# Splitting the GpSimd product of the scan states with C into two halves of two channel tiles

## The chip, the cores and the metric

The kernel runs on one core of a Trainium2 chip. The metric is the device time of one execution in microseconds (us). Five engines work side by side and meet only through semaphores: TensorE (PE in the profile, its weight loads are PEld), VectorE (DVE), ScalarE (ACT), GpSimd (POOL) and SyncE (SP), which only issues DMAs here.

## What is computed

The model is a Mamba block followed by attention and a mixture of experts. The change touches the selective scan of the Mamba block alone:

```
dA = exp(d_t[..., None] * A)
dBu = (d_t * u_t)[..., None] * B_t[:, None, :]
h = dA * h + dBu
y = einsum('bdn,bn->bd', h, C_t)
```

There are 2 batches, 2048 positions in time, 512 channels and 64 states. For each of the 64 states n the kernel scans h over time for all channels, multiplies h by C of that state, and sums the products over the states into y. Everything is float32.

## The kernel before, in words

The scan is one block of the program for each batch b (lines 752 to 942). A chunk c is 512 positions (CH = 4 chunks), and in a chunk the program walks over the NS = 64 states. One *step* k = c * 64 + n is one state of one chunk, so a batch has 256 steps and the program 512. The 512 channels are ND = 4 tiles m of 128 partitions. A half f is HB = 2 channel tiles, and NU = 2 halves make the four tiles. Most buffers exist twice, and q = n mod 2 chooses one.

In a step the engines do the following.

- ACT: `scale_b` (line 848, four activations) prepares what PE needs to spread B over the channels (`dBT`, `dg`); `decay` (line 856, four activations) writes `dA[q]`; `save_last` (line 862) keeps the last column of the states for the next chunk. `scale_b` of step k waits for the B products of step k - 2.
- PE: `b_products` (lines 802 and 804) writes the two PSUM buffers `dBu[0]` and `dBu[1]`, one for each half. There is one of each, so half f of step k + 1 waits until DVE has scanned half f of step k (`s_scan`). `accumulate` (line 812) adds `hc` of one step into `yT` in PSUM by 16 transposes against the identity. The order on PE is `b_products(k + 1)`, then `accumulate(k - 1)`, then `b_products(k + 2)`, and so on.
- DVE: `step` (line 936) runs four scans into `hst[q]`. Ahead of the first it waits for `s_hc` (POOL has finished with `hst[q]` of step k - 2), then `s_last`, then, for each half, `s_dBu`, and for each tile `s_dA`.
- POOL: line 916 multiplies `hst[w]` by the broadcast row of C, `cbc[r]`, into `hc[w]`, one operation of 128x2048 for each step. It waits for the C row (`s_cb`), for `accumulate(k - 2)` (`s_acc`), and for all four scans of the step (`s_scan`).
- SP: line 781 loads two rows of C at a time into `cbc[0]` or `cbc[1]`, when POOL has finished with the rows that lay there.

The semaphores start at a head start (`FREE_...`, line 771), so that the first steps find their buffers free. The order of the work on each engine is written out by hand as below, and loops over the states are hardware loops with two steps in a pass (four on POOL and SP).

Of the kernel before, what the change touches and what calls it, by code (L numbers as in the profile page):

```python
# [14 lines left out]
P = 128  # L15
F32 = mybir.dt.float32
BF16 = mybir.dt.bfloat16
ALU = mybir.AluOpType
# [4 lines left out]
BANK = 512  # L23
# [21 lines left out]
def adaln_mamba_moe(nc, t, out, dbg=None):  # L45
# [3 lines left out]
    ND = DI // P  # L49
    NS = t["A_log"].shape[1]  # L50
# [11 lines left out]
    TPC = BANK // P  # L62
# [4 lines left out]
    with ExitStack() as whole:  # L67
# [12 lines left out]
        def sb(ctx, name, shape, dt=F32):  # L80
            return ctx.enter_context(nc.sbuf_tensor(name, shape, dt))
# [12 lines left out]
        ident = sb(whole, "ident", [P, P])  # L94
# [407 lines left out]
        for b in range(B):  # L502
            lo = b * NT
            with ExitStack() as seq:
# [247 lines left out]
                with ExitStack() as ph:  # L752
                    HB = 2
                    NU = ND // HB
                    RN = 2
# [4 lines left out]
                    hst = [sb(ph, f"hst{b}_{q}", [P, ND, BANK]) for q in range(2)]  # L760
                    hc = [sb(ph, f"hc{b}_{q}", [P, ND, BANK]) for q in range(2)]
                    cbc = [sb(ph, f"cbc{b}_{r}", [P, RN, BANK]) for r in range(2)]
# [3 lines left out]
                    yT = psum(ph, f"yT{b}", [P, TPC, DI])  # L766
# [1 line left out]
                        sem(f"z{b}_{n}") for n in ("dbt", "dBu", "dA", "scan", "last", "hc", "acc", "keep", "init"))  # L768
                    s_cb = [sem(f"z{b}_cb{r}") for r in range(2)]
                    BEHIND = 2  # L770
                    FREE_SCAN, FREE_DBU, FREE_LAST, FREE_ACC, FREE_HC = ND * BEHIND, NU * BEHIND, BEHIND, BEHIND, 2 * RN
                    block = ph.enter_context(nc.Block())

                    @block.sync
                    def _(sp):
                        for c in range(CH):
                            with sp.Fori(0, NS - 2 * RN + 1, 2 * RN) as n:
                                for r in range(2):
                                    k = c * NS + n + r * RN
                                    sp.wait_ge(s_hc, k - RN + FREE_HC)  # L780
                                    sp.dma_start(cbc[r][:], c_dram[b, ds(n + r * RN, RN), c * BANK:(c + 1) * BANK]
                                                 .partition_broadcast(P)).then_inc(s_cb[r], 16)

                    @block.tensor
                    def _(pe):
                        pe.sem_inc(s_dBu, FREE_DBU)
                        pe.sem_inc(s_acc, FREE_ACC)

                        def b_products(c, n, q, first=False):

                            k = c * NS + n
                            pe.wait_ge(s_dbt, k + 1)
                            for f in range(NU):
                                if not first:
                                    pe.wait_ge(s_scan, k * ND - ND + (f + 1) * HB + FREE_SCAN)
                                for j in range(HB):
                                    m = f * HB + j
                                    for i in range(TPC):
                                        dst = dBu[f][:, j, i * P:(i + 1) * P]
                                        cols = slice(m * P, (m + 1) * P)  # L800
                                        if i < NC:
                                            last = nc.tensor.transpose(dst, dBT[q][:, i, cols], ident[:])  # L802
                                        else:
                                            last = nc.tensor.matmul(dst, duT[:, c * TPC + i, cols], dg[q][:, i - NC, :],  # L804
                                                                    start=True, stop=True)
                                last.then_inc(s_dBu, 1)

                        def accumulate(k, q, first=False, final=False):
                            pe.wait_ge(s_hc, k + 1 + FREE_HC)
                            for i in range(TPC):  # L810
                                for m in range(ND):
                                    last = nc.tensor.matmul(yT[:, i, m * P:(m + 1) * P], hc[q][:, m, i * P:(i + 1) * P],  # L812
                                                            ident[:], is_transpose=True,
                                                            start=first and m == 0, stop=final and m == ND - 1)
                            last.then_inc(s_acc, 1)

                        b_products(0, 0, 0, first=True)
                        for c in range(CH):
                            k = c * NS
                            b_products(c, 1, 1)  # L820
                            if c:
                                accumulate(k - 1, 1, final=True)
                            b_products(c, 2, 0)
                            if c:
                                pe.wait_ge(s_keep, c)
                            accumulate(k, 0, first=True)
                            with pe.Fori(2, NS - 3, 2) as n:
                                for q in range(2):
                                    b_products(c, n + (q + 1), 1 - q)
                                    accumulate(k + n + (q - 1), 1 - q)  # L830
                            b_products(c, NS - 1, 1)
                            accumulate(k + NS - 3, 1)
                            if c + 1 < CH:
                                b_products(c + 1, 0, 0)
                            accumulate(k + NS - 2, 0)
                        accumulate(CH * NS - 1, 1, final=True)

                    @block.scalar
                    def _(act):
# [24 lines left out]

                        def keep_y(c):

                            act.wait_ge(s_acc, c * NS + NS + FREE_ACC)
                            for i in range(TPC):
                                last = nc.scalar.activation(duT[:, c * TPC + i, :], yT[:, i, :], ACT.Copy)
                            last.then_inc(s_keep, 1)  # L870
# [33 lines left out]
                    @block.gpsimd  # L904
                    def _(pool):
                        pool.sem_inc(s_hc, FREE_HC)
                        for c in range(CH):
                            with pool.Fori(0, NS - 2 * RN + 1, 2 * RN) as n:
                                for r in range(2):
                                    for w in range(RN):  # L910
                                        k = c * NS + n + (r * RN + w)
                                        if w == 0:
                                            pool.wait_ge(s_cb[r], (c * NS + n) * (16 // (2 * RN)) + 16)
                                        pool.wait_ge(s_acc, k + 1 - 2 + FREE_ACC)
                                        pool.wait_ge(s_scan, k * ND + ND + FREE_SCAN)
                                        nc.gpsimd.tensor_tensor(hc[w][:], hst[w][:],  # L916
                                                                cbc[r][:, w, :].unsqueeze(1)
                                                                .to_broadcast([P, ND, BANK]), ALU.mult).then_inc(s_hc, 1)

                    @block.vector  # L920
                    def _(dve):
                        dve.sem_inc(s_scan, FREE_SCAN)
                        nc.vector.memset(hlast[:], 0.0).then_inc(s_init, 1)
                        dve.wait_ge(s_init, 1)

                        def step(c, n, q):

                            k = c * NS + n
                            dve.wait_ge(s_hc, k + 1 - 2 + FREE_HC)
                            dve.wait_ge(s_last, k + 1 - 2 + FREE_LAST)  # L930
                            for m in range(ND):
                                f, j = divmod(m, HB)
                                if j == 0:
                                    dve.wait_ge(s_dBu, k * NU + f + 1 + FREE_DBU)
                                dve.wait_ge(s_dA, k * ND + m + 1)
                                nc.vector.tensor_tensor_scan(hst[q][:, m, :], dA[q][:, m, :], dBu[f][:, j, :],  # L936
                                                             hlast[:, m, ds(n, 1)], ALU.mult, ALU.add).then_inc(s_scan, 1)

                        for c in range(CH):
                            with dve.Fori(0, NS - 1, 2) as n:  # L940
                                for q in range(2):
                                    step(c, n + q, q)
# [590 lines left out]
```

## Time and profile before

| what | value |
|---|---|
| three runs | 4450.41, 4454.50 and 4452.13 us, median 4452.13 us |
| profiled execution | 4454.3 us, its span 4452.5 us |
| mean granted TensorE clock | 0.943 of full speed |
| busy share of the span | PE 87%, PEld 72%, DVE 77%, ACT 62%, POOL 56% |
| first and last scan of batch 0 | start at 227.22 us and 1489.09 us |
| first and last POOL product of the program | start at 232.1 us and 3039.1 us |

The span goes from the first to the last instruction of the trace. The share of an engine is an average over stages of different kinds; the scan of the two batches fills some 2,530 us of the span. In a row of the timeline the first number is the start, the second the duration, both in us, and the bracket at its end is the idle time before it with what the profile takes to have ended it.

### The profile page before, as it was taken

The page shows a single profiled execution, that of the slowest core. Times are in us where ns is not written, and L with a number is a line of the kernel's source. Part 1 is how long each engine was busy: PE and PEld are TensorE (multiplying, and loading weights), DVE is VectorE, ACT ScalarE, POOL GpSimd, SP SyncE. Part 2 cuts the span into 40 slices and gives each one's busy share as a digit, 9 for nine tenths or more (in the row PEclk, how much of TensorE's full clock was granted, in tenths as well). Part 3 has the DMA queues.
Part 4 walks back from the last instruction along what each step waited for, and adds up shares of the span by engine and source line. Part 5 has one row for each costly group of instructions (what it writes and reads, how often), then busy time and mean ns, then how long its engine had stood idle before and what let it go on. Part 6 is the DMA issues. An engine that isn't in the chain of part 4 may idle for free. (4 is left out here: it accounts for less than half of the span.)

```text
span 4452.5 us, 88652 instructions
## 1 busy us (share of the span) xinstructions
PE 3891.2 (87%) x25872; PEld 3218.8 (72%) x25872; DVE 3424.9 (77%) x3847; ACT 2771.6 (62%) x5623; POOL 2513.8 (56%) x746
## 2 busy tenths in 40 slices
PE   4699999999999855999999999998489988979999
PEld 2288988989898623899888898986355555446666
DVE  6799999999999576999999999994744444772222
ACT  3699999999999326999999999993200023021111
POOL 1189999999999421999999999993100000010000
PEclk7699999999999976999999999999589999969999
DMA  2022222222212201222222222222100000010000
GB/s 78 29 56 53 52 54 55 52 52 55 54 52 52 66 38 24 51 53 52 54 55 52 52 55 54 52 52 61 33 0 0 0 10 1 0 38 5 10 13 10
DMA packets 103829, 176.26 MB, mean 40 GB/s; under 512 B 9296, under 2 KB 31440, under 8 KB 102736
## 3 DMA queue, kind: packets, MB, share of 16 engines
q1 hardware_dynamic: 103760, 175.44, 15.5%
q8 instruction: 32, 0.52, 0.1%
q14 instruction: 37, 0.30, 0.0%
HBM read 161.78 MB, written 13.63 MB: 39 GB/s over the span
## 5 line engine op out<-in xcount | busy, mean ns | idle before, releaser
L936 DVE TENSOR_TENSOR_SCAN hst<-dA,hlast,dBu 128x512 f32<-128x512 f32 x2048 | 2451.0, 1261 | 84.6 <-ACT dA L856 56.9
L916 POOL TENSOR_TENSOR hc<-hst,cbc 128x2048 f32<-128x2048 f32 x512 | 2336.1, 4563 | 216.4 <-DVE hst L936 213.1
L856 ACT ACTIVATE dA<-xd,a_neg 128x512 f32<-128x512 f32 x2048 | 1304.7, 708 | 0.0
L804 PE MATMUL dBu<-dg,duT 128*128 128x128 f32 x8192 | 1251.6, 275 | 0.0
L804 PEld LDWEIGHTS dBu<-dg,duT 128*128 128x128 f32 x8192 | 1078.4, 192 | 0.0
L812 PE MATMUL yT<-ident,hc 128*128 128x128 f32 x8192 | 979.7, 273 | 8.7 <-POOL hc L916 8.7
L802 PE MATMUL dBu<-ident,dBT 128*128 128x128 f32 x4096 | 812.1, 280 | 170.2 <-DVE hst L936 156.6
L812 PEld LDWEIGHTS yT<-ident,hc 128*128 128x128 f32 x8192 | 912.8, 141 | 9.7 <-POOL hc L916 9.7
L848 ACT ACTIVATE dBT<-duT,bT 128x512 f32<-128x512 f32 x1024 | 684.5, 716 | 220.0 <-PE dBu L804 219.2
L802 PEld LDWEIGHTS dBu<-ident,dBT 128*128 128x128 f32 x4096 | 490.0, 141 | 268.4 <-DVE hst L936 256.3
L1489 DVE SCALAR_TENSOR_TENSOR hs<-psm,rw,hs 128x256 f32 x256 | 112.2, 480 | 324.2 <-PE psm L1451 324.1
L1121 PE MATMUL psq<-wq,q_nT 128*128 128x384 f32 x1024 | 338.2, 489 | 13.6 <-POOL q_nT L1103 13.6
L848 ACT ACTIVATE dg<-ident,bT 128x128 f32<-128x128 f32 x1024 | 347.7, 387 | 0.0
L1121 PEld LDWEIGHTS psq<-wq,q_nT 128*128 128x128 f32 x1024 | 193.3, 191 | 142.1 <-issue 16.0
L1472 ACT ACTIVATE inter<-psg 128x512 f32<-128x512 f32 x128 | 76.4, 597 | 330.6 <-PE psg L1440 330.6
L1502 POOL TENSOR_TENSOR resid<-resid,hs x8 | 18.8, 2350 | 442.7 <-DVE hs L1494 442.7
L1151 DVE SCALAR_TENSOR_TENSOR q_acc<-psq,rw,q_acc 128x384 f32<-128x384 f32 x224 | 138.5, 618 | 161.2 <-PE psq L1121 161.2
L1440 PE MATMUL psg<-n2T,w 128*128 x512 | 232.0, 599 | 13.1 <-ACTq L1465 13.1
L1451 PEld LDWEIGHTS psm<-w,inter 128*128 128x128 f32 x1024 | 194.6, 190 | 50.3 <-issue 26.8
L1451 PE MATMUL psm<-w,inter 128*128 128x256 f32 x1024 | 230.2, 379 | 0.0
L1162 ACT ACTIVATE qT<-q_pst 128x128 f32 x32 | 8.9, 278 | 324.4 <-PE q_pst L1111 324.4
L1103 POOL COPY q_nT<-n1T 128x256 f32 x32 | 12.8, 402 | 319.5 <-PE psq L1121 307.0
(192 smaller groups left out, 2783.4 us busy)
## 6 DMA issues: line engine op xcount, KB each, us to landing
cbc<-c_dram SPq DMA_DIRECT2D x256, 512.0 KB, 4.9
u_dram<-u SPq DMA_DIRECT2D x8, 1024.0 KB, 3.9
ur<-u_dram SPq DMA_DIRECT2D x8, 1024.0 KB, 6.8
resid<-in_x SPq DMA_DIRECT2D x8, 512.0 KB, 7.9
w<-in_w SPq DMA_DIRECT2D x4, 1024.0 KB, 9.0
out<-resid SPq DMA_DIRECT2D x8, 512.0 KB, 2.9
wq<-in_qkv SPq DMA_DIRECT2D x6, 512.0 KB, 7.4
wmod<-in_wmod SPq DMA_DIRECT2D x1, 1536.0 KB, 6.3
```

What stands on the lines that cost most here:

```text
L802: last = nc.tensor.transpose(dst, dBT[q][:, i, cols], ident[:])
L804: last = nc.tensor.matmul(dst, duT[:, c * TPC + i, cols], dg[q][:, i - NC, :], start=True, stop=True)
L812: last = nc.tensor.matmul(yT[:, i, m * P:(m + 1) * P], hc[q][:, m, i * P:(i + 1) * P], ident[:], is_transpose=True, start=first and m == 0 ...
L848: last = nc.scalar.activation(dst, src, ACT.Copy, scale=bT[:, c * TPC + i, ds(n, 1)])
L856: nc.scalar.activation(dA[q][:, m, :], xd[:, m, c * BANK:(c + 1) * BANK], ACT.Exp, scale=a_neg[:, m, ds(n, 1)]).then_inc(s_dA, 1)
L916: nc.gpsimd.tensor_tensor(hc[w][:], hst[w][:], cbc[r][:, w, :].unsqueeze(1) .to_broadcast([P, ND, BANK]), ALU.mult).then_inc(s_hc, 1)
L936: nc.vector.tensor_tensor_scan(hst[q][:, m, :], dA[q][:, m, :], dBu[f][:, j, :], hlast[:, m, ds(n, 1)], ALU.mult, ALU.add).then_inc(s_scan, 1)
L1121: last = nc.tensor.matmul(psq[:, e % RING, 0:QKV], nTb[p][:, k, :], wq[:, k, e, :], start=(k == 0), stop=(k == KC - 1))
L1151: nc.vector.scalar_tensor_tensor(out=acc[p][:], in0=psq[:, e % RING, 0:QKV], scalar=w_e, in1=acc[p][:], op0=ALU.mult, op1=ALU.add).then_in ...
L1440: last = nc.tensor.matmul(psg[:, e % 2, m, :], w1[:, k, e, m * P:(m + 1) * P], n2T[:, k, ds(c * BANK, BANK)], start=(k == 0), stop=(k == K ...
L1451: last = nc.tensor.matmul(psm[:, e % 2, i, :], inter[e % 2][:, m, i * P:(i + 1) * P], w2[:, m, e, :], start=(m == 0), stop=(m == KI - 1))
L1489: nc.vector.scalar_tensor_tensor(out=acc, in0=psm[:, e % 2, i, :], scalar=w_e, in1=acc, op0=ALU.mult, op1=ALU.add).then_inc(s_cb, 1)
```

## The change

POOL's product of a step becomes two operations of 128x1024, one for each half of the channel tiles. Each half waits for its own two scans and for its own half of `accumulate(k - 2)`. `accumulate` does its 16 transposes in two groups of eight, each with a wait and a semaphore increment of its own. DVE waits for POOL's half f ahead of the first scan of half f, where it waited for the whole product ahead of the step. SP and ACT wait for the same work as before, counted in halves.

```diff
-                    FREE_SCAN, FREE_DBU, FREE_LAST, FREE_ACC, FREE_HC = ND * BEHIND, NU * BEHIND, BEHIND, BEHIND, 2 * RN
+                    FREE_SCAN, FREE_DBU, FREE_LAST, FREE_ACC, FREE_HC = ND * BEHIND, NU * BEHIND, BEHIND, NU * BEHIND, 2 * RN * NU
...
-                                    sp.wait_ge(s_hc, k - RN + FREE_HC)
+                                    sp.wait_ge(s_hc, k * NU - RN * NU + FREE_HC)
...
                         def accumulate(k, q, first=False, final=False):
-                            pe.wait_ge(s_hc, k + 1 + FREE_HC)
-                            for i in range(TPC):
-                                for m in range(ND):
-                                    last = nc.tensor.matmul(yT[:, i, m * P:(m + 1) * P], hc[q][:, m, i * P:(i + 1) * P],
-                                                            ident[:], is_transpose=True,
-                                                            start=first and m == 0, stop=final and m == ND - 1)
-                            last.then_inc(s_acc, 1)
+                            for f in range(NU):
+                                pe.wait_ge(s_hc, k * NU + f + 1 + FREE_HC)
+                                for i in range(TPC):
+                                    for m in range(f * HB, (f + 1) * HB):
+                                        last = nc.tensor.matmul(yT[:, i, m * P:(m + 1) * P],
+                                                                hc[q][:, m, i * P:(i + 1) * P],
+                                                                ident[:], is_transpose=True,
+                                                                start=first and m == 0, stop=final and m == ND - 1)
+                                last.then_inc(s_acc, 1)
...
-                            act.wait_ge(s_acc, c * NS + NS + FREE_ACC)
+                            act.wait_ge(s_acc, (c * NS + NS) * NU + FREE_ACC)
...
-                                        pool.wait_ge(s_acc, k + 1 - 2 + FREE_ACC)
-                                        pool.wait_ge(s_scan, k * ND + ND + FREE_SCAN)
-                                        nc.gpsimd.tensor_tensor(hc[w][:], hst[w][:],
-                                                                cbc[r][:, w, :].unsqueeze(1)
-                                                                .to_broadcast([P, ND, BANK]), ALU.mult).then_inc(s_hc, 1)
+                                        for f in range(NU):
+                                            half = slice(f * HB, (f + 1) * HB)
+                                            pool.wait_ge(s_acc, k * NU - 2 * NU + f + 1 + FREE_ACC)
+                                            pool.wait_ge(s_scan, k * ND + (f + 1) * HB + FREE_SCAN)
+                                            nc.gpsimd.tensor_tensor(hc[w][:, half, :], hst[w][:, half, :],
+                                                                    cbc[r][:, w, :].unsqueeze(1)
+                                                                    .to_broadcast([P, HB, BANK]),
+                                                                    ALU.mult).then_inc(s_hc, 1)
...
-                            dve.wait_ge(s_hc, k + 1 - 2 + FREE_HC)
                             dve.wait_ge(s_last, k + 1 - 2 + FREE_LAST)
                             for m in range(ND):
                                 f, j = divmod(m, HB)
                                 if j == 0:
+                                    dve.wait_ge(s_hc, k * NU - 2 * NU + f + 1 + FREE_HC)
                                     dve.wait_ge(s_dBu, k * NU + f + 1 + FREE_DBU)
```

## Rows read from the trace of the kernel before

**Rows 1.** Busy time of each engine by stretch (start:end, length, busy, clock, DMA).

```profile
1000.00:1200.00 200.00, 187.26 (x1621) 179.48 (x1620) 193.97 (x163) 183.04 (x369) 184.80 (x42) 1.00 0.22 53
```

**Rows 2.** The page's groups: busy us, mean ns, idle before and releaser.

```profile
L936 DVE TENSOR_TENSOR_SCAN hst<-dA,hlast,dBu 128x512 f32<-128x512 f32 x2048 | 2451.0, 1261 | 84.6 <-ACT dA L856 56.9
L916 POOL TENSOR_TENSOR hc<-hst,cbc 128x2048 f32<-128x2048 f32 x512 | 2336.1, 4563 | 216.4 <-DVE hst L936 213.1
```

**Rows 3.** Timeline of DVE, the first steps of batch 0 and its last.

```profile
227.22 9.48 DVE L936 TENSOR_TENSOR_SCAN hst<-dA,hlast,dBu 128x512 f32<-128x512 f32 x8 [4.69 <-PE dBu L804]
237.05 9.50 DVE L936 TENSOR_TENSOR_SCAN hst<-dA,hlast,dBu 128x512 f32<-128x512 f32 x8 [0.36 <-POOL hc L916]
...
1485.55 4.80 DVE L936 TENSOR_TENSOR_SCAN hst<-dA,hlast,dBu 128x512 f32<-128x512 f32 x4 [0.32 <-PE dBu L804]
```

**Rows 4.** Timeline of one pass in the middle of batch 0, DVE and POOL.

```profile
1001.39 4.57 POOL L916 TENSOR_TENSOR hc<-hst,cbc 128x2048 f32<-128x2048 f32 x1 [0.31 <-DVE hst L936]
...
1001.53 9.66 DVE L936 TENSOR_TENSOR_SCAN hst<-dA,hlast,dBu 128x512 f32<-128x512 f32 x8 [0.21 <-ACT dA L856]
...
1005.07 1.25 DVE L936 TENSOR_TENSOR_SCAN hst<-dA,hlast,dBu 128x512 f32<-128x512 f32 x1
...
1006.39 1.28 DVE L936 TENSOR_TENSOR_SCAN hst<-dA,hlast,dBu 128x512 f32<-128x512 f32 x1
...
1006.40 4.57 POOL L916 TENSOR_TENSOR hc<-hst,cbc 128x2048 f32<-128x2048 f32 x1 [0.44 <-DVE hst L936]
...
1011.41 9.65 DVE L936 TENSOR_TENSOR_SCAN hst<-dA,hlast,dBu 128x512 f32<-128x512 f32 x8 [0.22 <-ACT dA L856]
```

**Rows 5.** Timeline of PE in the same pass.

```profile
1006.38 0.44 PE L802 MATMUL dBu<-ident,dBT 128*128 128x128 f32 x2 [0.38 <-DVE hst L936]
...
1007.31 0.61 PE L804 MATMUL dBu<-dg,duT 128*128 128x128 f32 x4
1007.76 1.91 PE L812 MATMUL yT<-ident,hc 128*128 128x128 f32 x16
1009.51 0.38 PE L802 MATMUL dBu<-ident,dBT 128*128 128x128 f32 x2
...
1010.39 0.61 PE L804 MATMUL dBu<-dg,duT 128*128 128x128 f32 x4
```

**Rows 6.** Timeline near 236 us: POOL's first two products, PE's dBu for step 2.

```profile
232.09 4.54 POOL L916 TENSOR_TENSOR hc<-hst,cbc 128x2048 f32<-128x2048 f32 x1 [13.41 <-DVE hst L936]
...
235.41 0.61 PE L804 MATMUL dBu<-dg,duT 128*128 128x128 f32 x4
...
236.77 4.57 POOL L916 TENSOR_TENSOR hc<-hst,cbc 128x2048 f32<-128x2048 f32 x1
```

**Rows 7.** Timeline: PE's first dBu half; a PE result and the DVE instruction behind it.

```profile
225.93 1.06 PE L804 MATMUL dBu<-dg,duT 128*128 128x128 f32 x4
...
4102.45 0.59 PE L1451 MATMUL psm<-w,inter 128*128 128x256 f32 x2
...
4103.28 0.88 DVE L1489 SCALAR_TENSOR_TENSOR hs<-psm,rw,hs 128x256 f32 x2 [0.85 <-PE psm L1451]
```

**Rows 8.** POOL's groups by form (count, busy us, mean ns, idle before).

```profile
L747 POOL TENSOR_TENSOR u<-u,xd 128x1024 f32<-128x1024 f32 x16 | 37.6, 2348 | 250.1 <-DVE xd L738 250.1
```

**Rows 9.** Timeline of POOL where one operation follows another at once.

```profile
57.25 8.80 POOL L420 TENSOR_TENSOR t_gsrc<-h,mod 128x4096 f32<-128x4096 f32 x1 [55.76 <-SPq L313]
66.14 8.80 POOL L424 TENSOR_TENSOR resid<-resid,t_gsrc 128x4096 f32<-128x4096 f32 x1
...
3589.74 0.30 POOL L1218 CAST ident_b<-ident 128x128 bf16<-128x128 f32 x1
3589.98 0.30 POOL L1225 COPY qs<-qT 128x128 f32 x1
```

**Rows 10.** Timeline of ACT behind PE's B products, the same pass.

```profile
1008.06 1.34 ACT L848 ACTIVATE dBT<-duT,bT 128x512 f32<-128x512 f32 x2 [0.53 <-PE dBu L804]
```

**Rows 11.** The loads of C: time from issue to landing.

```profile
DMA to landing us min/median/max: 4.6/4.9/8.4
```

**Rows 12.** Timeline of the end of the scan in batch 0 and in batch 1.

```profile
1490.43 4.51 POOL L916 TENSOR_TENSOR hc<-hst,cbc 128x2048 f32<-128x2048 f32 x1 [0.59 <-DVE hst L936]
1494.99 1.97 PE L812 MATMUL yT<-ident,hc 128*128 128x128 f32 x16 [3.14 <-POOL hc L916]
...
3043.68 3.50 PE L812 MATMUL yT<-ident,hc 128*128 128x128 f32 x16 [3.00 <-POOL hc L916]
```

## The prediction, made before the change was run

> **What bounds the kernel now.** I began with the busy shares by stretch, because the shares of the page are averages. Inside a scan DVE is busy 194.0 of 200 us, PE 187.3, POOL 184.8 and ACT 183.0 [rows 1]. No engine is far from full, so busy time alone names none, and what matters is the loop of waits that closes last. The page's groups give the pieces: a scan of 1261 ns, a POOL product of 4563 ns, and only 84.6 us of idle time before DVE's scans [rows 2].
>
> That idle time is smaller than the true slack, since consecutive scans overlap in the records. The eight scans of the first pass, which wait for nothing, take 9.48 us from first start to last end [rows 3]; seven pitches and one scan of 1.26 us give 1.17 us a scan, 4.70 us a step. The real step is longer: from 227.22 to 1485.55 us there are 255 steps [rows 3], 4.935 us each, 9.87 us for two. DVE alone would need 9.39.
>
> The timeline shows who takes the other 0.48 us. Follow step by step [rows 4]: a step's first scan starts at 1001.53, its last ends at 1005.07 + 1.25 = 1006.32 (4.79 us); POOL starts its product at 1006.40 (0.08); the product ends at 1010.97 (4.57); DVE starts the scans that overwrite this `hst` at 1011.41 (0.44). Sum 9.88 us, the period of two steps: with two buffers, scan and product of the same buffer must take turns. The odd step does the same: product from 1001.39 to 1005.96, scan at 1006.39, 0.43 later.
>
> A second loop is almost as long, and it doesn't go away. PE starts half 1 of `dBu` when the same scans end, at 1006.38 (0.06 after 1006.32), does `accumulate`, then half 0 of `dBu` for the next step but one, which ends at 1010.39 + 0.61 = 1011.00: 4.62 us without a gap [rows 5]. That is 0.03 us after POOL's product. Which of the two holds DVE? Step 2 separates them: PE's half was done at 235.41 + 0.61 = 236.02, POOL's first product at 232.09 + 4.54 = 236.63 [rows 6], and DVE started at 237.05 [rows 3], 0.42 us after POOL as ever. So it is POOL's release that counts, and 0.42 us is its usual lag; behind that wait DVE still has to go through the waits for `s_last`, `s_dBu` and `s_dA`. (The profile puts most of this idle time down to ACT's `dA` [rows 2, 4], the last wait in the list and long satisfied.)
>
> **The change part by part.** *DVE's wait for POOL.* Half 0 of `hst` is free when POOL's first half operation ends. This starts 0.08 us after the second scan of a step instead of the fourth, and is half as long. By the duration below it ends some 2.5 us before DVE wants the buffer, half 1 likewise. The POOL loop stops binding; what is late next is PE's `dBu`.
>
> *The PE loop, after the change:* scans of a step 4.80, to PE 0.06, PE 4.62, PE to DVE w. For w there are rows. PE's very first `dBu` half ended at 225.93 + 1.06 = 226.99 [rows 7] and DVE, which could wait only for it, began at 227.22: 0.23 us. In the expert stage a result of PE ended at 4102.45 + 0.59 = 4103.04 and DVE began at 4103.28: 0.24 us [rows 7]. The least lag behind PE in this stage is ACT's 0.13 us (PE's half 1 ends at 1007.31 + 0.61 = 1007.92, ACT begins at 1008.06) [rows 5, 10]; the most is 0.42, if DVE's lag is the same whoever releases it. I take 0.23, the same wait of the same code. Period of two steps: 4.80 + 0.06 + 4.62 + 0.23 = 9.71 us, against 9.87: 0.16 us saved for two steps. 127 pairs in each batch, 254 in all: 0.16 x 254 = 41 us. With 0.13 it is 0.26 x 254 = 66; with 0.42 the period is 9.90 and nothing is saved.
>
> TensorE's ends are modelled, which could spoil such small gaps. "Perfetto Trace Analysis" of the Trainium skill (the section on the life of a TensorE instruction) says the same: the end is computed from the instruction's size. An error common to all PE rows cancels in the sum above, as 4.62 and 0.23 lean on it with opposite signs.
>
> *POOL's own time.* 512 operations become 1024. 16 float32 products of 128x1024 took 2348 ns each [rows 8], so a step costs 2 x 2.348 = 4.70 us instead of 4.563, 0.13 more, plus the gap g behind each. POOL must stay under 9.71 / 2 = 4.86 a step, so g may be up to 0.08. From above: one product that waited for a product before it by semaphore started at 66.14, 0.09 after that ended at 66.05 [rows 9], and the second product of the scan started 0.14 after the first ended (236.77 against 236.63 [rows 6]), though there it waited for scans too. From below: a POOL copy with a wait in its loop, already satisfied, started at 3589.98, 0.06 before the end of the one ahead (3589.74 + 0.30) [rows 9]. The new halves are of that last kind when they are late, and when they are early they wait for DVE, which is harmless. I take g = 0 or less: 4.70, hidden behind 4.86, cost nothing. With g = 0.09 POOL would set 4.88 a step, 9.75 a pair, saving 0.12 x 254 = 30 us; with g = 0.12 it would be 4.94, no saving.
>
> There is a rule that speaks against this part. The row's 0.13 us is larger; by either, POOL stays under 4.86 without a gap.
>
> *PE.* The same 16 transposes in another order. The added wait and increment in their middle are covered: at the two joints of today, which have a wait each, PE goes on without a break (1007.76 to 1009.51 us is 16 pitches of 0.109) [rows 5]. Uncovered it would be perhaps 0.05 us for each step, on the binding loop: half of it counts, 13 us. *DVE's two added waits* (one net) lie ahead of a scan and behind a running one of 1.26 us: nothing, and half 0's stands ahead of `s_dBu`, not behind. Were they exposed, what queues behind is the scans, and so everything. *`s_acc` by halves:* `accumulate(k - 2)` runs 1.4 to 3.3 us after the start of scans k, so its first half ends about when the second scan does: no delay; the whole would have been late by 0.9 us. *The loads of C:* freed after half 1 as before. Available from release to use were 3 x 4.93 + 0.08 - 4.65 = 10.2 us, now 2 x 4.86 + 2.5 - 2.43 = 9.8. The slowest load lands in 8.4 [rows 11]. Covered. *ACT* now waits 0.53 us for PE at `scale_b` [rows 10] and follows.
>
> *The ends.* Behind the last scan comes a product of 4.51 us and 16 transposes of 1.97 [rows 12]. Now it is a half product of 2.35 and eight transposes (1.0), the other half done meanwhile: 3.1 us less in batch 0, and about 3.9 in batch 1, whose transposes took 3.50 [rows 12]. Together 7 us.
>
> **The sum.** 41 + 7 = 48 us from the profiled execution's 4454.3 gives 4406; that one is 2.2 us above the median of 4452.1, so against the median 4404. I say 4405 us, 1.1% faster.
>
> **The rivals.**
>
> *PE's release is as slow as POOL's (w = 0.42).* For: the two releases are 0.03 us apart, and a program can't be seen to wait for the earlier. Against: the two rows of 0.23. Only the ends are gained: 4452 - 7 = 4445, within 0.2%. Chance 0.11.
>
> *POOL becomes the bound, mildly.* g between 0.08 and 0.12: 4415 to 4445. For: the product of 4563 ns is 64 ns longer than a line through 2.348 us (1024 elements) and 8.80 us (4096) gives [rows 8, 9], so halves among scans may take 2.38. Against: the copy that overlapped. Chance 0.11, most of it still faster.
>
> *POOL becomes the bound, and the kernel slower.* The mechanism is its sequencer: if it goes through the waits of a half only when the half before has ended, as DVE spends 0.35 us on three waits, the gap is 0.15 to 0.2. It decides from 2.348 + g = 2.47, g = 0.12. At 0.2 a step is 5.10: + 0.16 x 508 - 7 = + 76, 4528 us; at 0.15, with halves of 2.38, 5.06: 4509. Against: rows 9, and that POOL starts 0.08 after a scan now, with three waits behind it. Chance 0.08.
>
> *No second loop binds, DVE does.* If PE's half 0 is ready earlier than its modelled end says, steps shrink to 4.70: 0.48 x 254 = 122, 4323 us. Against: 0.23 is measured from the same model, and PE's 4.62 us have no pause to give up. Chance 0.04.
>
> **How the numbers follow.** The forecast (PE loop, w 0.13 to 0.3, POOL hidden) has 0.66: 4379 to 4422. The three runs of before lie within 0.1%, so 0.2%, 9 us, is what can be told from no change. Range: from 4383 (w just above the least) to 4446 (only the ends gained); outside it the slow rival, the DVE floor and the forecast's last edge, under 2 in 10. Faster: 0.66 + 0.04 + 0.08 of POOL's mild case = 0.78. Same: 0.11 + 0.03 = 0.14. Slower 0.08.
>
> **What would show it.** Right: in mid-batch a period of 9.71 us for two steps; DVE's first scan 0.23 us after PE's half 0 and over 2 us after POOL's release; POOL halves of 2.35 us starting 0.08 after a scan, with idle time before each. Wrong: POOL's halves back to back and DVE waiting for `hc` (the bound moved to POOL); a gap inside PE's transposes; DVE 0.4 us behind PE.

## The result, and the profile after

The changed kernel takes 4431.97 us (median of 5 runs, 4431.14 to 4432.87) against 4452.18; the ratio is 0.9954, 95% interval 0.9940 to 0.9969. It is 0.46% faster, 20 us. Forecast were 47 us and 4405. The time lies in the stated range; the gain is less than half of the one forecast.

The page's groups of the kernel after (busy us, mean ns, idle before and its releaser) answer to [rows 2] and [rows 8]:

```profile
L941 DVE TENSOR_TENSOR_SCAN hst<-dA,hlast,dBu 128x512 f32<-128x512 f32 x2048 | 2428.2, 1258 | 90.8 <-POOL hc L920 55.2
L920 POOL TENSOR_TENSOR hc<-hst,cbc 128x1024 f32<-128x1024 f32 x1024 | 2410.6, 2370 | 121.2 <-DVE hst L941 72.2
```

POOL's busy time grew by 75 us (2410.6 against 2336.1), and it had 121 us of idle time left. The profile names POOL as what DVE waited for; the timeline shows that this is wrong. DVE, POOL and PE in the pass of the kernel after that answers to [rows 4, 5]:

```profile
1002.96 0.61 PE L804 MATMUL dBu<-dg,duT 128*128 128x128 f32 x4
...
1003.63 0.61 PE L804 MATMUL dBu<-dg,duT 128*128 128x128 f32 x4
1004.30 0.20 PEld L802 LDWEIGHTS dBu<-ident,dBT 128*128 128x128 f32 x2 [0.25 <-DVE hst L941]
...
1004.56 7.14 DVE L941 TENSOR_TENSOR_SCAN hst<-dA,hlast,dBu 128x512 f32<-128x512 f32 x6 [0.32 <-POOL hc L920]
...
1007.10 4.72 POOL L920 TENSOR_TENSOR hc<-hst,cbc 128x1024 f32<-128x1024 f32 x2 [0.20 <-DVE hst L941]
...
1012.00 2.38 POOL L920 TENSOR_TENSOR hc<-hst,cbc 128x1024 f32<-128x1024 f32 x1 [0.18 <-PE yT L813]
```

POOL starts half 0 of this step at 1007.10 and half 1 directly behind (4.72 us for both), so what DVE needs for its next scan of this buffer, at 1014.36, is free at 1009.47. The other neighbour is near: PE's half 0 of `dBu` ends at 1003.63 + 0.61 = 1004.24, and DVE starts 0.32 us later. The period is in DVE's own timeline. Passes from the first chunk of batch 0 and from its last:

```profile
250.73 9.48 DVE L941 TENSOR_TENSOR_SCAN hst<-dA,hlast,dBu 128x512 f32<-128x512 f32 x8 [0.29 <-ACT dA L858]
260.51 9.48 DVE L941 TENSOR_TENSOR_SCAN hst<-dA,hlast,dBu 128x512 f32<-128x512 f32 x8 [0.29 <-ACT dA L858]
...
1463.10 9.48 DVE L941 TENSOR_TENSOR_SCAN hst<-dA,hlast,dBu 128x512 f32<-128x512 f32 x8 [0.41 <-POOL hc L920]
1472.99 9.48 DVE L941 TENSOR_TENSOR_SCAN hst<-dA,hlast,dBu 128x512 f32<-128x512 f32 x8 [0.41 <-POOL hc L920]
```

Eight scans take 9.48 us without a break, then comes a gap, now once for two steps. The starts are 9.78 us apart in the first chunk of each batch, 9.89 in the last chunk of batch 0, and 9.80 in all others (as from 1004.56 to 1014.36 above). The kernel before had 9.85 in the first chunk and 9.87 to 9.88 later.

From the first scan to the start of step 255 that is 6.9 us less in batch 0 and 9.8 in batch 1. The ends answer to [rows 12]:

```profile
1480.43 4.67 POOL L920 TENSOR_TENSOR hc<-hst,cbc 128x1024 f32<-128x1024 f32 x2 [0.20 <-PE yT L813]
...
1485.16 1.09 PE L813 MATMUL yT<-ident,hc 128*128 128x128 f32 x8 [1.21 <-POOL hc L920]
...
3019.53 1.09 PE L813 MATMUL yT<-ident,hc 128*128 128x128 f32 x8 [1.23 <-POOL hc L920]
```

From the start of step 255 to ACT's first copy of `yT` it took 11.4 and 13.0 us before and 8.6 and 8.4 now: 7.4 us together, where 7 had been forecast. All told 24 us in the two scans; the spans differ by 22.3, so some 2 us are lost elsewhere.

### The profile page after: what moved, and what is told of

Read it like the earlier page. It is cut to its first block and busy times, and to the rows that moved or that the text cites. A ratio compares the mean times of both kernels' runs of the same rounds, so it can differ in the third digit from the quotient of the medians.

```text
span 4430.2 us, 91180 instructions
## 1 busy us (share of the span) xinstructions
PE 3892.0 (88%) x25872; PEld 3218.5 (73%) x25872; DVE 3404.0 (77%) x3847; ACT 2771.3 (63%) x5623; POOL 2587.8 (58%) x1258
## 5 line engine op out<-in xcount | busy, mean ns | idle before, releaser
L920 POOL TENSOR_TENSOR hc<-hst,cbc 128x1024 f32<-128x1024 f32 x1024 | 2410.6, 2370 | 121.2 <-DVE hst L941 72.2
```

Source lines behind the costliest of these rows:

```text
L920: nc.gpsimd.tensor_tensor(hc[w][:, half, :], hst[w][:, half, :], cbc[r][:, w, :].unsqueeze(1) .to_broadcast([P, HB, BANK]), ALU.mult).then ...
```

## The experiments

All were compared with the kernel before on the same chip. The first four ask who holds DVE, before and after.

**Half of PE's transposes left out, after and before.**

```diff
-                                for i in range(TPC):
+                                for i in range(TPC if first or final else TPC // 2):
```

> The changed kernel, with eight instead of 16 transposes in each accumulate but the first and the last of a chunk's sum (half of the columns of y are left out). Theory, PE loop: scan end, dBu half 1, accumulate, dBu half 0, scan is what holds DVE now; it gets 0.87 us shorter, the gap before DVE's scans goes, and DVE alone sets 9.39 to 9.45 us for two steps (9.77 to 9.89 now): about 4330 us. Rival, POOL: its half products with their gaps (2.57 + 2.33 us) are the bound: the period stays near 9.80, 4425 to 4432 us.

> The kernel before, with the same eight transposes left out of each accumulate. Theory: before the change the loop of scan and whole product (4.79 + 0.08 + 4.57 + 0.43 us) held DVE and PE's was 0.1 us short of it: the period stays 9.85 to 9.88, 4445 to 4452 us. Rival: PE's loop held DVE before too, and the time falls toward 4350 us.

After the change: 4327.8 us (ratio 0.9721, 0.9703 to 0.9738). Before it: 4453.9 (1.0003, 0.9993 to 1.0014). DVE in the first, and POOL in the second:

```profile
994.67 17.66 DVE L941 TENSOR_TENSOR_SCAN hst<-dA,hlast,dBu 128x512 f32<-128x512 f32 x15
```

```profile
1000.53 4.55 POOL L916 TENSOR_TENSOR hc<-hst,cbc 128x2048 f32<-128x2048 f32 x1 [0.37 <-DVE hst L936]
1005.47 4.56 POOL L916 TENSOR_TENSOR hc<-hst,cbc 128x2048 f32<-128x2048 f32 x1 [0.39 <-DVE hst L936]
```

The same cut is worth 104 us after the change and nothing before it. With it DVE's scans follow each other without a gap, and before the change the whole products still come every 4.94 us. So PE's loop binds after, the loop through POOL before, as forecast.

**POOL's halves over half of their columns, after.**

```diff
-nc.gpsimd.tensor_tensor(hc[w][:, half, :], hst[w][:, half, :],
+nc.gpsimd.tensor_tensor(hc[w][:, half, 0:BANK // 2], hst[w][:, half, 0:BANK // 2],
...
```

> The changed kernel, with each half product over 256 instead of 512 columns of its two tiles (half of the product is left out). Theory, PE loop: POOL's halves of 2.37 us aren't on the path; the period stays 9.77 to 9.89 and only the two ends give about 1 us each: 4428 to 4431 us. Rival, POOL is the bound: with halves of about 1.3 us the period falls to DVE's 9.4 and the time to about 4330 us.

4430.0 us (0.9950, 0.9932 to 0.9968). POOL's product fell from 2.37 to 1.28 us, its idle time rose to 1219 us, and the periods stayed 9.77, 9.80 and 9.89:

```profile
L920 POOL TENSOR_TENSOR hc<-hst,cbc 128x512 f32<-128x512 f32 x1024 | 1310.4, 1280 | 1218.7 <-DVE hst L941 892.4
```

POOL is off the path, and the rival that it had become the bound is out.

**Whole products, DVE's wait for POOL behind its other two.**

```diff
-                            dve.wait_ge(s_hc, k + 1 - 2 + FREE_HC)
...
                                     dve.wait_ge(s_dBu, k * NU + f + 1 + FREE_DBU)
+                                if m == 0:
+                                    dve.wait_ge(s_hc, k + 1 - 2 + FREE_HC)
```

> The kernel before with whole products, only DVE's wait for POOL moved behind its waits for s_last and s_dBu. Theory: most of the 0.43 us from the end of the product to the first scan is DVE's queue going through the waits and register operations behind that wait; moved to the end of the list it costs about 0.2 us less, the loop through POOL falls under PE's, and the period is PE's 9.77 to 9.89: 4430 to 4438 us, most of what the change brought, with nothing split. Rival: the lag is that of the release itself, or the split is needed: 4452 us.

4438.5 us (0.9971, 0.9959 to 0.9982): the order of DVE's waits alone brings 14 of the 20 us, at the upper edge of what was expected; the ends are worth the rest. PE's half 0 ended at 1005.46 and DVE began at 1005.80, with three register operations in DVE's queue between.

**One wait of DVE for both halves: ahead of `s_last`, or right ahead of `s_dBu`.** The first asked whether DVE's release by halves matters, the second came later.

```diff
+                            dve.wait_ge(s_hc, k * NU - 2 * NU + NU + FREE_HC)
                             dve.wait_ge(s_last, k + 1 - 2 + FREE_LAST)
...
-                                    dve.wait_ge(s_hc, k * NU - 2 * NU + f + 1 + FREE_HC)
```

> The changed kernel, but DVE waits once, ahead of a step, for both halves of the product of step k - 2. Theory: a buffer is free some 2.4 us before DVE wants it, with the whole as with the halves, so the halves of this release are worth nothing: 4430 to 4434 us. Rival: DVE's release by halves is what the gain came from: 4445 us or more.

The second, right ahead of `s_dBu`, differs from the changed kernel by this:

```diff
-                                    dve.wait_ge(s_hc, k * NU - 2 * NU + f + 1 + FREE_HC)
+                                    if f == 0:
+                                        dve.wait_ge(s_hc, k * NU - 2 * NU + NU + FREE_HC)
```

> The changed kernel, with a single wait for both halves of the product, right ahead of that for s_dBu at the start of the step, and none in the middle. Theory (the place beside s_dBu costs): 9.77 to 9.89 us, 4428 to 4434 us. Rival (the wait in the middle costs): 4405 to 4409 us.

4407.1 us (0.9899, 0.9884 to 0.9915) and 4406.9 (0.9896, 0.9880 to 0.9913). Neither expectation of the first was met: taking the halves out of this wait brings another 25 us, and the period is 9.70 and 9.73, in all chunks. The time forecast for the change is that of this kernel. The second contradicted my next theory, that the place beside `s_dBu` was the trouble.

**Half 0's wait ahead of `s_last`, half 1's left in the middle of the step.**

```diff
+                            dve.wait_ge(s_hc, k * NU - 2 * NU + 1 + FREE_HC)
                             dve.wait_ge(s_last, k + 1 - 2 + FREE_LAST)
...
-                                    dve.wait_ge(s_hc, k * NU - 2 * NU + f + 1 + FREE_HC)
+                                    if f:
+                                        dve.wait_ge(s_hc, k * NU - 2 * NU + f + 1 + FREE_HC)
```

> The changed kernel, with DVE's wait for half 0 of the product moved ahead of the one for s_last; half 1's stays beside s_dBu in the middle of the step. Theory: what cost 25 us is that the change put the wait for s_hc right beside the one for s_dBu on which DVE is held, so that the lag behind PE grew from 0.25 to 0.32 or 0.41 us; with it away from there the period is 9.70 to 9.73: 4405 to 4409 us, as with one wait for the whole. Rival: the added wait in the middle of the step is what costs: 4430 to 4434 us.

4432.4 us (0.9953, 0.9937 to 0.9969), no better than the changed kernel; this theory fell too. With the two runs before, its rival (the added wait in the middle costs) was still open. The list of DVE's instructions gave the next theory. DVE's queue (DVEq in the profile) holds, besides the scans, register operations (`FUSED_REGOPS`, `ALU_OP`) that compute the number for the next wait. In the changed kernel, the numbers for the waits for `s_hc` and `s_dBu` are the same (2k + 5 at half 0), so no register operation stands between these two waits: they are a pair. In this kernel `s_last` and `s_dBu` are such a pair, as the number 2k + 5 has been computed for `s_hc` ahead of them. In the two kernels of 4407 us a register operation stands between any two waits.

**A head start higher by one, and by two.** Nothing else is changed, nobody waits for other work; only the numbers differ, by 1 or 2, and so a register operation parts the pair of waits at the start of a step (by one), or both pairs (by two).

```diff
-... NU * BEHIND, 2 * RN * NU
+... NU * BEHIND, 2 * RN * NU + 1
```

> The changed kernel with one constant other: the head start of s_hc is 1 higher, for all who count it. No engine waits for anything else, but DVE's value for s_hc at the start of a step is then no longer the one for s_dBu, so a register operation comes between the two waits; in the middle of the step they stay a pair without one. Theory, pair at the start: where two waits stand directly one behind the other ahead of one queue instruction, the release of the second takes longer to act, by 0.07 us and more: 9.70 to 9.73 us, 4405 to 4409 us. Rival, middle: the pair or the added wait in the middle of the step costs: 4430 to 4434 us.

> The same with a head start 2 higher: a register operation then comes between the waits of both halves, one more in the queue than before. Theory, pair at the start: 4405 to 4409 us like the one above. If the middle pair costs: this one 4405 to 4409 us and the one above 4430. If the number of waits costs, whatever stands between them: both 4430 us or more.

4411.0 us (0.9908, 0.9891 to 0.9925) and 4409.6 (0.9907, 0.9891 to 0.9924), both with the periods 9.70 and 9.73. The second wait in the middle costs nothing, an added register operation ahead of the wait for `s_dBu` costs nothing, the pair at the start costs 21 us. The trace shows what a pair is. Line 939 is the wait for `s_dBu`; its instructions in DVE's queue over the whole execution, in the kernel after (the first row) and with the head start higher by one (the second):

```profile
L939 DVEq EVENT_SEMAPHORE  x1024: 21/21/21, 226.0 to 3013.6; - x171
```

```profile
L939 DVEq EVENT_SEMAPHORE  x512: 21/21/21, 228.5 to 2994.3; - x171
```

This `EVENT_SEMAPHORE` is an instruction for the wait alone. The kernel after has one for each of its 1024 halves; with the head start higher by one only the 512 in the middle of a step are left, which come while a scan is running; by two, and with a single wait, there is none. So the second wait of a pair gets a queue instruction of its own, and at the start of a step DVE is held on it. The start times agree. PE's last row of half 0 ends at 1004.24 in the kernel after, at 1008.38 + 0.61 = 1008.99 in the one with a single wait; these are the `EVENT_SEMAPHORE` and the register operation behind it (count, ns, first and last start), after:

```profile
L939 DVEq EVENT_SEMAPHORE  x1: 21/21/21, 1004.3 to 1004.3; - x1
L940 DVEq FUSED_REGOPS  x1: 53/53/53, 1004.4 to 1004.4; - x1
```

and with the single wait, where the register operation is the first behind PE's end and the scan starts at 1009.24:

```profile
L940 DVEq FUSED_REGOPS  x1: 53/53/53, 1009.0 to 1009.0; - x1
```

In narrow windows of the trace the two register operations start 0.11 and 0.04 us behind PE's end, and the scan 0.21 us behind each. The `EVENT_SEMAPHORE` starts 0.04 us behind PE's end, and the next instruction 0.07 us after it: that is the difference.

**`s_dBu` as the last wait of all.** In the changed kernel the wait for `s_dBu` goes behind that for `s_dA`.

```diff
-                                    dve.wait_ge(s_dBu, k * NU + f + 1 + FREE_DBU)
                                 dve.wait_ge(s_dA, k * ND + m + 1)
+                                if j == 0:
+                                    dve.wait_ge(s_dBu, k * NU + f + 1 + FREE_DBU)
```

> The changed kernel with DVE's wait for s_dBu moved behind its wait for s_dA. Theory: of the 0.32 to 0.41 us between PE's dBu and the scan, one register operation with its wait (about 0.1 us) lay behind that wait; the period falls to 9.67 to 9.79 us: 4404 to 4418 us. Rival: the lag is that of the release, not of DVE's queue: 4432 us.

4400.0 us (0.9884, 0.9869 to 0.9899), period 9.67 and 9.70: one register operation less between release and scan. The wait for `s_dBu` has an `EVENT_SEMAPHORE` here too, now directly behind the one for `s_dA`; PE's end to scan is 0.04 + 0.07 + 0.11 = 0.22 us. What this order would give without the pair was not run.

**POOL waits for the whole of `accumulate(k - 2)`.**

```diff
-                                            pool.wait_ge(s_acc, k * NU - 2 * NU + f + 1 + FREE_ACC)
+                                            if f == 0:
+                                                pool.wait_ge(s_acc, k * NU - NU + FREE_ACC)
```

> The changed kernel, with POOL waiting for the whole of accumulate(k - 2) ahead of half 0 of its product. POOL starts half 0 about 0.9 us later, but has over 2 us to spare before DVE wants the buffer; only the two ends lose some 0.8 us each: 4431 to 4435 us. Rival: POOL's halves then fall behind and DVE waits for them: 4445 us or more.

4435.4 us (0.9958, 0.9941 to 0.9975), the periods as in the changed kernel. So halves of `s_acc` are worth nothing in the steps here, and at most the ends: the 3.4 us more are not clear of the spread of its runs, 4430.6 to 4437.0.

**PE's order woven by halves, with half products and with whole ones.** In both the body of PE's loop becomes:

```
b_half(c, n + (q + 1), 1 - q, 1)
acc_half(k + n + (q - 1), 1 - q, 0)
b_half(c, n + (q + 2), q, 0)
acc_half(k + n + (q - 1), 1 - q, 1)
```

> The changed kernel with PE's order woven by halves: dBu half 1 of step k + 1, transposes of half 0 of step k - 1, dBu half 0 of step k + 2, transposes of half 1. Theory, PE loop: half 0 of dBu is ready about 0.7 us earlier after a scan, so DVE waits for nobody and sets 9.39 to 9.45 us for two steps: 4325 to 4340 us. Rival: PE's total of 4.46 us with its handovers, or POOL's halves (2.33 us each back to back, 4.66), hold the step at 4.8 or more: 4390 to 4430 us.

> The kernel before with whole products, with both cheaper edits: DVE's wait for POOL moved behind s_dBu, and PE's order woven by halves. Theory: PE's loop is out of the way and the loop of scan and whole product binds again, 4.79 + 0.08 + 4.57 + about 0.27 = 9.71 us: 4408 to 4414 us. It shows what the split of the product is worth once PE's loop is gone: the 75 us between this and the woven kernel with halves. Rival: the split product is worth nothing even then: both give the same time.

With halves 4323.6 us (0.9716, 0.9703 to 0.9730), 2.8% faster than before and the best kernel here. With whole products 4462.9 (1.0026, 1.0016 to 1.0037), slower than before, which I had not expected. Busy time of the first by stretch, as in [rows 1], and a product of the second:

```profile
1000.00:1200.00 200.00, 199.10 (x1703) 185.86 (x1702) 199.43 (x172) 191.52 (x387) 198.98 (x86) 1.00 0.25 57
```

```profile
1001.98 1.04 PE L812 MATMUL yT<-ident,hc 128*128 128x128 f32 x8
...
1003.18 4.56 POOL L934 TENSOR_TENSOR hc<-hst,cbc 128x2048 f32<-128x2048 f32 x1 [0.52 <-PE yT L812]
```

With halves DVE, POOL and PE are all full. With whole products the second eight transposes (from 1001.98, end 1003.02) now come behind the B products, and POOL, which needs both groups before it may overwrite `hc`, starts only then. So the split is worth 139 us with this order on PE. That there the halves of `s_acc` are what matters follows from these rows; no run took them out alone.

## Why the prediction fell short, point by point

- *The POOL loop binds before, and PE's is second.* Right, and shown: the cut of PE's work is worth nothing before and 104 us after, the cut of POOL's nothing after.
- *POOL's halves are hidden.* Right. They took 2.37 us, between the 2.348 taken and the 2.38 of the rival, and a half behind a late one starts 0.03 to 0.06 us before its end: g was below 0. The fixed cost that "GPSIMD Engine Reference" of the Trainium skill (§ 3.1) puts on each instruction shows as 2 x 2.370 - 4.563 = 0.18 us a step, and nobody waited for it.
- *The loads of C, ACT, the order of the transposes:* no cost, right. *The ends:* 7 us forecast, 7.4 measured.
- *"DVE's two added waits (one net) lie ahead of a scan and behind a running one of 1.26 us: nothing, and half 0's stands ahead of `s_dBu`, not behind."* This is the step that failed. The term of the sum that it left too small is PE's lag w, taken as 0.23 us from a wait that stood alone. By putting `s_hc` directly ahead of `s_dBu` with an equal number, the change gave the wait for `s_dBu` a queue instruction of its own, and w became 0.30 in the first chunks, 0.32 in most others, and 0.41 in the last chunk of batch 0. The periods 9.78, 9.80 and 9.89 follow from 9.48 (4.80 + 0.06 + 4.62, as in the sum) + w. Without the pair they are 9.70 and 9.73, against the 9.71 of the sum, and the time is 4407 to 4411, against 4405. So the added wait is satisfied long before, and yet not free: DVE isn't scanning when PE's release comes, and the instruction that the pair brings lies behind that release. For half 1's wait, behind a running scan, the price of nothing was right.
- *The row of 0.23* was read from the first chunk of the kernel before. There, as in the first chunk of each kernel here, the last register operation ahead of the scan takes 0.08 us with its wait, and 0.11 later on; so the lag of a wait that stands alone is 0.23 there and 0.25 elsewhere.
- *The rival of w = 0.42* was right in size for one of the eight chunks, but not in its reason: a release by PE acts after 0.04 us, as one by POOL does. What makes the lag are the queue instructions behind the wait, at about 0.10 us each: four from POOL's release before the change (0.44), three in the kernel with `s_hc` last (0.34), two with the single wait (0.25). The kernel after has two and the `EVENT_SEMAPHORE` (0.32).

Open: why the lag is 0.41 in the last chunk of batch 0. There the gap lies ahead of even steps, elsewhere ahead of odd ones. The register operation behind the `EVENT_SEMAPHORE` then starts 0.17 us after it instead of 0.07. It came back in the same chunk in three other kernels with such a pair at the start of a step (`a_pool_short`, `a_hc_first`, `a_acc_whole`), not in the one with `s_dBu` last, which has a pair too, and in none without one.

## What to carry to other kernels

When a loop of waits is shortened, price the next loop from the release to the start of the waiting instruction, with every wait and register operation that its queue has behind that wait; an added wait that is long satisfied can still cost there, if it changes what the queue holds. Put the wait that is satisfied last at the end of the list, and look in the trace whether it has got an `EVENT_SEMAPHORE` of its own. Before halving an operation to shorten its loop, see which loop is second: here the order of PE's work was worth 108 us more, but only together with the halves.

## What the runs showed of the hardware

- DVE's queue: about 0.04 us from a release to the start of the next queue instruction, 0.09 to 0.11 us for each register operation with its wait, though the operation itself takes 40 to 64 ns; 0.07 us for an `EVENT_SEMAPHORE` of 21 ns. Behind a running scan all of it is hidden.
- A wait gets an `EVENT_SEMAPHORE` here when no register operation stands between it and the wait ahead, as, by the code, its number has been computed before: 1024 in the changed kernel, 512 with a head start higher by one, none with two. The head start higher by one changed the time by 0.5% with no other edit.
- POOL's consecutive operations overlap by 0.03 to 0.06 us in the records, also when each has satisfied waits of its own.
